# Adjacency-times-LayerNorm kernel on 8 cores: the place of the row-tile scale in ScalarE's order

**Trace summary.** One profiled execution on the slowest core, in us unless ns is written; L12 is line 12 of the kernel. 1 busy time (PEld: TensorE's weight loads), 2 busy tenths in 40 slices (PEclk: granted clock), 3 DMA queues, 4 the chain that ended last, 5 costly groups with the idle time before them and its releaser, 6 DMA issues.

```text
span 696.3 us, 6451 instructions; the slowest of 8 cores (668.9 to 696.3 us)
## 1 busy us (share of the span) xinstructions
PE 522.6 (75%) x1280; PEld 259.3 (37%) x1280; DVE 354.5 (51%) x548; ACT 241.0 (35%) x369; POOL 392.2 (56%) x386
## 2 busy tenths in 40 slices
PE   1758648655535487965787765899699999999997
PEld 0423213222212233322333322344235546566786
DVE  4454554433543374454533744755378555655554
ACT  1434334222213253333332333332233334444550
POOL 2633633778999944456666686548877663100005
PEclk9998897986768898999867898999989999999999
DMA  7999999999999999999999999999999999999994
GB/s 262 421 418 426 427 421 423 422 421 422 419 421 418 424 384 412 422 425 417 425 422 424 423 415 420 371 408 416 422 409 406 416 412 401 377 415 422 424 414 158
DMA packets 41223, 282.10 MB, mean 405 GB/s; under 512 B 4576, under 2 KB 4704, under 8 KB 18912
## 3 DMA queue, kind: packets, MB, share of 16 engines
q1 hardware_dynamic: 38304, 276.45, 96.0%
q10 hardware_dynamic: 2880, 5.24, 2.0%
HBM read 279.58 MB, written 2.10 MB: 405 GB/s over the span
## 4 chain that ended last, share of the span: by engine, by line
DMA 56%; PE 17%; DVE 12%; POOL 8%; issue 4%; SPq 1%; ACT 1%; DVEq 0%; POOLq 0%; ACTq 0%
DMA row_sb<-rows 49%; PE acc L541 11%; DMA at<-turned 7%; POOL at_sum L801 7%; DVE sums L677 7%; PE acc L583 3%; DVE parts L743 3%; PE acc L571 2%; ACT row_sb L615 1%; DVE at L790 1%; SPq L459 1%; ACT hd_own L645 0%; POOL dis_own L828 0%; DVE blocks L733 0%; DVE folded L737 0%
## 5 line engine op out<-in xcount | busy, mean ns | idle before, releaser
L541 PE MATMUL acc<-at,xs 128*128 128x512 f32 (+1 forms) x752 | 360.0, 639 | 150.1 <-ACT xs L621 150.1
L801 POOL TENSOR_TENSOR at_sum<-at_sum,at 128x512 f32<-128x512 f32 (+1 forms) x282 | 324.6, 1151 | 138.3 <-DMA at<-turned 107.0
L677 DVE TENSOR_REDUCE sums<-row_sb 128x1 f32<-128x1368 f32 (+1 forms) x135 | 212.5, 1574 | 279.2 <-DMA row_sb<-rows 279.1
L541 PEld LDWEIGHTS acc<-at,xs 128*128 128x128 f32 x752 | 159.2, 216 | 346.4 <-issue 343.7
L615 ACT ACTIVATE row_sb<-row_sb 128x1368 f32<-128x1368 f32 (+1 forms) x135 | 180.6, 1338 | 278.7 <-DMA row_sb<-rows 278.2
L541 PE MATMUL acc<-at,hd_own 128*128 128x512 f32 (+1 forms) x280 | 106.4, 532 | 2.7 <-ACT hd_own L645 2.7
L811 POOL TENSOR_TENSOR dis<-dis,mhalf 128x1 f32<-128x1 f32 x48 | 26.4, 550 | 106.2 <-DVE dis L682 106.2
L541 PEld LDWEIGHTS acc<-at,hd_own 128*128 128x128 f32 x280 | 53.0, 190 | 55.3 <-issue 53.4
L621 ACT ACTIVATE xs<-xs,dis 128x256 f32<-128x256 f32 x44 | 22.3, 508 | 106.8 <-POOL dis L811 106.8
L702 DVE TENSOR_SCALAR xs<-xs,mv,rstd 128x256 f32<-128x256 f32 x48 | 29.5, 620 | 2.9 <-POOL rstd L817 2.9
L817 POOL TENSOR_TENSOR rstd<-vare,mhalf 128x2 f32<-128x2 f32 x24 | 17.0, 708 | 20.9 <-DVE vare L697 20.9
(11 more groups left out here) (44 smaller groups left out, 132.5 us busy)
## 6 DMA issues: line engine op xcount, KB each, us to landing
row_sb<-rows SPq DMA_DIRECT2D x90, 1368.0 KB, 11.8
row_sb<-rows SPq DMA_DIRECT2D x45, 1360.0 KB, 12.6
at<-turned SPq DMA_DIRECT2D x64, 512.0 KB, 13.9
at<-turned SPq DMA_DIRECT2D x31, 1024.0 KB, 12.8
at<-rows SPq DMA_DIRECT2D x6, 1368.0 KB, 15.7
xs<-x_others ACTq DMA_DIRECT2D x20, 256.0 KB, 8.0
at<-rows SPq DMA_DIRECT2D x2, 1360.0 KB, 14.7
hd_own<-x_own SPq DMA_DIRECT2D x4, 512.0 KB, 12.7
```

Source lines behind the costliest of these rows:

```text
L541: last = pe.matmul(acc[h][a][:, at_column:at_column + T * CHUNKS[c][5]], scaled[:, h * T:(h + 1) * T], chunk_tile(c, j), start=(k == FIRST ...
L677: nc.vector.tensor_reduce(row_sum(q), row_piece(q), AX_X, ALU.add).then_inc(dve_summed, 1)
L801: nc.gpsimd.tensor_tensor(columns, columns, chunk_tile(c, j), ALU.add).then_inc(chunk_added, 1)
```

**Timings so far.**

| | before |
|---|---|
| median of 3 runs | 698.13 us (696.8 to 700.6) |
| the profiled execution | 697.79 us |
| its span, core 3 (the slowest) | 696.3 us |
| the spans of the other working cores, 1, 5 and 7 | 694.5, 694.8, 694.4 us |
| PE (TensorE) busy | 522.6 us (75%) |
| POOL (GpSimd) busy | 392.2 us (56%) |
| DVE (VectorE) busy | 354.5 us (51%) |
| ACT (ScalarE) busy | 241.0 us (35%) |
| DMA, mean over the span | 405 GB/s, 282.10 MB |
| PE waited for ACT's scale (L621) | 150.1 us |
| ACT's scale waited for POOL's power | 106.8 us |

**Computes.**

```python
def reference(x, adj, W, b):            # x 8192x256, adj 8192x8192, all float32
    h = maximum(layernorm(x, axis=-1), 0.0)
    deg = adj.sum(axis=1)
    dis = (deg + 1e-8) ** (-0.5)
    a_norm = dis[:, None] * adj * dis[None, :]
    return x + (a_norm @ h) @ W.T + b
```

**Change tried.** In ScalarE's list the scale of tile n stands at n + 1.3 where it stood at n + 1.13; that of the last tile stays at n + 1. The instructions are the same. At n + 1.13 the scale is ahead of the next tile's first row sum (n + 1.167); at n + 1.3 it is behind that sum and ahead of the second one (n + 1.5).

```diff
 ACT_ORDER = sorted(
     [(LOAD_STEP[q], 0, "sum", q) for q, load in enumerate(LOADS) if load[3] == "act"]
-    + [(n + 1.13 if n < OTHERS - 1 else n + 1, 1, "scale", n) for n in range(OTHERS)]
+    + [(n + 1.3 if n < OTHERS - 1 else n + 1, 1, "scale", n) for n in range(OTHERS)]
     + [(X_STEP[i], 3, "x", i) for i in range(GROUP_SLOTS, GROUPS)]
     + [(0.6, 5, "late_hT", i) for i in range(LATE)] + [(0.9, 5, "late_hW", i) for i in range(LATE)]
     + [(TURN_STEP[e] + SCALE_LAG, 2, "scale_own", e) for e in range(len(PARTS))]
```

**Effect.** The edit cost 1.1% of the run time.

The changed kernel took 706.4 us (median of 4 runs, 705.67 to 707.46) against 698.6 us before (median of 4). The ratio is 1.0114, with a 95% interval of 1.0096 to 1.0132: slower by 1.1%, or 7.8 us. In the profiled execution (705.69 us) the slowest core was core 7, with a span of 704.3 us; before, core 7 took 694.4 us.

A forecast was written before the change was run, and what follows sets the result against it. The prediction took transfers to set the pace until about 500 us and TensorE to set the end from 503.78 us. It summed 698.1 + 4.3 (tile 34) - 0.6 (row buffers) = 701.8 us, range 697.5 to 705.5.

The forecast's parts named there:

- the main mechanism: At tile 34 the moved scale also crosses the scaling of own part 3, so TensorE gets it too late after 503 us.
- The gap: Before tile 34's products TensorE, in order, waits some 5.3 us, as the scale starts only at about 537.0 us.
- the sum of 4.3 us for that gap: At tile 34, a gap of some 5.3 us less the part taken back at 571.12 us leaves 4.3 us.
- Time taken back: The idle 1.06 us of TensorE at 571.12 us, before an own tile, takes back a part of tile 34's gap.
- until about 500 us TensorE has gaps in every tile: Before about 500 us transfers set the pace, near 420 GB/s; a scale one row sum later falls into TensorE's gaps.
- The 0.6 us of gain from row buffers that come free earlier: Before 503 us ScalarE no longer holds back landed row loads while waiting for a power; counted as 0.6 us gained.

**Why the prediction was wrong on the size and right on the main mechanism.**

The main cause is the one that was forecast: the scale of tile 34 crossed not only a row sum but also the scaling of own part 3, which waits for GpSimd, in a stretch in which TensorE has no time to spare. Moving that one scale and no other gave 705.8 us, a ratio of 1.0114 (1.0091 to 1.0137), against 706.4 us and 1.0114 for the whole change. The forecast was 701.8 us with a range up to 705.5, and the measured time lies above it.

- The gap. The prediction had TensorE wait 5.3 us for tile 34; it waited 5.2 us on three cores and 3.6 us on the fourth, where slow products ahead had used up 1.7 us of the wait. This step held.
- The step that failed is the sum of 4.3 us for that gap: it counted idle time alone. Behind the gap the granted clock was 0.50 (1.2 GHz), and the 12 products of tile 34 took 7.9 to 8.5 us instead of 5.3 us, 2.6 to 3.1 us more, on three cores; on the fourth they took 5.4 us. With tile 34 alone moved and the gap filled by products with zeros, tile 34 started no earlier but ran in 5.4 us, and the kernel took 702.7 us instead of 705.8 us. So the gap costs about 8 us on three cores and not 5, and the slowest core sets the time. The profile of before had the sign: 16 products behind 6.06 us of idle time took 9.76 us, and 16 products took 7.03 us where TensorE had been busy.
- Time taken back. The prediction subtracted the 1.06 us of idle time at own part 4 on core 3. It was right for core 3, whose span grew least (5.2 us), and wrong for the kernel: the other cores had only 0.74, 0.55 and none above 0.2 us to give, and the slowest core sets the time.
- The prediction held that until about 500 us TensorE has gaps in every tile, and that a scale one row sum later falls into them. Its own row of busy tenths has TensorE busy for 90% or more from 452 to 487 us, and for two tiles just ahead of that stretch the step failed. The scales of tiles 27 and 28 came 1.7 and 2.5 us later on core 7, and TensorE with them; SyncE, which issues loads in order, waited for those products, and GpSimd's additions began 2.1 us later. With these two put back, the time from GpSimd's power for own part 1 to its next additions was 10.2 us again on core 7, against 12.1 us with the change and 10.1 us before; on core 3 it stayed at 11.8 us. The kernel took 705.2 us, 1.2 us less, a difference within the intervals.
- The 0.6 us of gain from row buffers that come free earlier. Nothing of it is seen: on core 7 ScalarE's wait for the power in front of the scale fell from 110.3 to 5.9 us, but its wait ahead of row sums rose from 268.9 to 375.8 us, and tile 32 began no earlier on any core but 1.0 to 2.1 us later.
- Not foreseen, and hidden in the measured outcome: tile 43. With tile 34 back ahead of own part 3 and every moved scale still behind a row sum, the kernel took 703.5 us and not 699 to 700.5, as TensorE now stood idle for 0.5 to 4.1 us before tile 43, whose scale waited for the load of the sum ahead of it. With that scale put back too, 700.8 us; with those of tiles 27, 28 and 34 as well, 699.3 us, a ratio of 1.0009 (0.9992 to 1.0025). The costs do not add up one by one (the whole is 7.8 us, tile 34 alone 7.1 us, the rest without it 4.8 us), since a delay at tile 34 swallows a later wait at tile 43.

What stays open is how much of the 7.8 us is due to tiles 27 and 28 by themselves; a difference between the whole change (706.4 us) and tile 34 alone (705.8 us) is not shown, as their ratios are the same.

**What to carry to other kernels.**

When an entry of a static order is moved by a fixed distance everywhere, list each thing that it crosses at each place: here all 47 moved entries crossed a 1.5 us sum, and one of them also an entry with a wait of its own, which alone brought 7.1 us. Price a gap on TensorE as the idle time and the slow products behind it, and read the second from a gap of the same length in the trace. Then look for the next wait behind them: the slow products of tile 32 cost nothing, because the products after them waited for a scaling anyway (they began 11.06 us after tile 32, whether its products took 9.76 us or 7.11 us). Where loads are issued in order and wait for products, a later product delays loads that have nothing to do with it; and when a cost is removed, look for the next wait before adding up gains.

**What the runs showed of the hardware that was not expected.**

A gap of 5.2 us on TensorE was followed by 2.6 to 3.1 us of loss at a granted clock of 0.50 (1.2 GHz) in the changed kernel, and by 1.5 to 3.2 us with tile 34 alone moved (12 products in 6.82 to 8.46 us instead of 5.31 us), for the same length of gap. Products with zeros as weights were enough to hold the granted clock at 1.00: with tile 34 alone moved, 5.3 us of them made the kernel 3.1 us faster.
